# The loop turn starts and ends inside the last stage

### Which function is being tuned?

```python
x = x + _L0_conv_ref(_gn(x), ...)
x = x + _L1_conv_ref(_gn(x), ...)
x = x + _L2_conv_ref(_gn(x), L2_conv_filt_w)
x = x + _L3_conv_ref(_gn(x), ...)
return x

# inside L1, on 3 sequences of 32 channels per image, D_INNER 256, D_STATE 16, 1024 positions
def step(h, inp):
    dt_t, B_t, C_t, x_t = inp
    h = h * jnp.exp(dt_t[..., None] * A) + (dt_t * x_t)[..., None] * B_t[:, None, :]
    return (h, jnp.einsum('nds,ns->nd', h, C_t))
y = ys.transpose(1, 0, 2) + xc * D
y = y * jax.nn.silu(z)
return y @ out_proj_W.T

# the end of L3: a depthwise 3x3 on v, attention over channels, a 1x1
kf, vf = jnp.split(dwconv3x3(conv1x1(out, w_kv), w_kvconv), 2, axis=1)
outf = jnp.einsum('bhde,bhdn->bhen', attnf, vf).reshape(b, c, h, w)
return conv1x1(outf, w_projf)
```

### Which lines change?

The turn no longer holds the end of its own last unit: the last two `y` products, the last C multiplication, the skip, gate, output product and keep of unit 5 stand in the first five steps of the next turn (and once more in the block behind the loop). The second half of the 3x3 product, the addition behind it and the store of the result also stand in the next turn, in slots 0 to 9, and the loads of `x_back`, `x_kept` and `x_front` behind them. Broadcast B row, `da` and C rows of the next turn's first steps are made at the end of a turn. The other stages begin at stage 11 instead of 1, the turn has 192 slots instead of 204, and some paces change. `hs` has 4 buffers instead of 5; the setup clears six more tiles. The diff, cut (other waits change only by the shifted counts):

```diff
-NH = 5
+NH = 4
...
 def prep_pe(pe, k, between=True):
...
-    if k:
-        pe.wait_ge(S("scan_out"), k)
+    if between:
+        pe.wait_ge(S("scan_out"), k + 1)
...
+    n %= STEPS
     return n // (2 * DS), n // DS % 2, n % DS
+AHEAD = 2
+def scan_rows(sp, q):
+    first = PER * q
+    k = first // DS
+    if k and first % DS == 0:
+        sp.wait_ge(S("c_rows"), 16 * k)
+    sp.dma_start(cc[:, q % NC].rearrange("p s f -> p (s f)"),
+                 c_rows[k % 2, first % DS:first % DS + PER, :].rearrange("s f -> (s f)").unsqueeze(0)
+                 .broadcast_to([128, PER * HALF])).then_inc(S(f"c_in{q % NC}"), 16)
+def rows_in(q):
+    return 16 * (q // NC + (1 if q % NC >= AHEAD else 0))
 def scan_sync(sp):
-    for q in range(STEPS // PER):
-        first = PER * q
-        k = first // DS
-        if q >= NC:
-            yield 2 * PER * (q - NC + 1) + 1
-            sp.wait_ge(S("scan_hc"), PER * (q - NC + 1))
-        else:
-            yield 0
-        if k and first % DS == 0:
-            sp.wait_ge(S("c_rows"), 16 * k)
-        sp.dma_start(cc[:, q % NC].rearrange("p s f -> p (s f)"),
-                     c_rows[k % 2, first % DS:first % DS + PER, :].rearrange("s f -> (s f)").unsqueeze(0)
-                     .broadcast_to([128, PER * HALF])).then_inc(S(f"c_in{q % NC}"), 16)
-    yield 2 * STEPS + 1
+    for q in range(AHEAD, STEPS // PER + AHEAD):
+        yield 2 * PER * (q - NC + 1) + 1
+        sp.wait_ge(S("scan_hc"), PER * q - 3)
+        scan_rows(sp, q)
+    yield 2 * STEPS - 1
+    for q in range(STEPS // PER, STEPS // PER + AHEAD):
+        sp.wait_ge(S(f"c_in{q % NC}"), rows_in(q))
     sp.wait_ge(S("c_rows"), 16 * UNITS)
...
 def scan_pe_y(pe, n):
...
-    pe.wait_ge(S("scan_hc"), n + 1)
-    if s == 0 and n:
-        pe.wait_ge(S("scan_y_left"), n // DS)
+    if n > -2:
+        pe.wait_ge(S("scan_hc"), n + 2)
+    if s == 0:
+        pe.wait_ge(S("scan_y_left"), n // DS + 1)
...
 def scan_dve_input(dve, n):
...
-    dve.wait_ge(S("scan_bc"), n + 1)
+    if n:
+        dve.wait_ge(S("scan_bc"), n)
...
 def scan_dve_states(dve, n):
...
-    if n >= NH:
-        dve.wait_ge(S("scan_y"), n - NH + 1)
-    dve.wait_ge(S("scan_da"), n + 1)
+    if n > 1:
+        dve.wait_ge(S("scan_y"), n - 1)
+        dve.wait_ge(S("scan_da"), n - 1)
...
 def unit_end(n, lag):
     m = n - lag
-    return m // DS if m >= 0 and m % DS == DS - 1 else None
+    return m // DS if m >= -1 and m % DS == DS - 1 else None
 def scan_pe(pe, slot):
     n = slot // 2
     if slot % 2 == 0:
-        if n + BC_AHEAD < STEPS:
-            scan_pe_bc(pe, n + BC_AHEAD)
+        scan_pe_bc(pe, n + BC_AHEAD)
     else:
-        if 0 <= n - Y_LAG < STEPS:
-            scan_pe_y(pe, n - Y_LAG)
+        scan_pe_y(pe, n - Y_LAG)
         if unit_end(n, OUT_LAG) is not None:
             scan_pe_out(pe, unit_end(n, OUT_LAG))
...
 def scan_gp(pool, slot):
     n = slot // 2
     if slot % 2:
-        if n < STEPS:
+        if n < STEPS - 1:
             scan_pool(pool, n)
         if unit_end(n, GATE_LAG) is not None:
             scan_pool_gate(pool, unit_end(n, GATE_LAG))
...
 def l1b_pe(pe):
     yield 0
+    pe.wait_ge(S("scan_out"), 1)
+    pe.wait_ge(S("l3_out"), 1)
...
-    for k in range(2):
-        for t in range(K3 * K3):
-            if t % K3 == 0:
-                yield 32 + K3 * k + t // K3
-            dy, dx = t // K3, t % K3
-            ins = nc.tensor.matmul(PA[0:C, half(k)], tt[:, t, :], qp[:, dy + H // 2 * k:dy + H // 2 * (k + 1), dx:dx + W],
+    for dy in range(K3):
+        yield 32 + dy
+        for dx in range(K3):
+            t = K3 * dy + dx
+            nc.tensor.matmul(PA[0:C, half(0)], tt[:, t, :], qp[:, dy:dy + H // 2, dx:dx + W],
+                             start=(t == 0), stop=(t == K3 * K3 - 1))
+def l3_end_pe(pe):
+    for dy in range(K3):
+        yield END_AT + 2 * dy
+        for dx in range(K3):
+            t = K3 * dy + dx
+            ins = nc.tensor.matmul(PA[0:C, half(1)], tt[:, t, :], qp[:, dy + H // 2:dy + H, dx:dx + W],
                                    start=(t == 0), stop=(t == K3 * K3 - 1))
     ins.then_inc(S("l3_final"), 1)
...
-    yield 38
-    dve.wait_ge(S("l3_final"), 1)
-    nc.vector.tensor_tensor(sq[:], x_back[:], PA[0:C, :], ALU.add).then_inc(S("l3_out"), 1)
+def l3_end_dve(dve, nth=1):
+    yield END_AT + 7
+    dve.wait_ge(S("l3_final"), nth)
+    nc.vector.tensor_tensor(x_back[:], x_back[:], PA[0:C, :], ALU.add).then_inc(S("l3_out"), 1)
+def turn_sync(sp, row, new):
+    yield END_AT + 8
+    sp.wait_ge(S("l3_out"), 1)
+    sp.dma_start(out[row], x_back[:]).then_inc(S("stored"), 16)
+    yield END_AT + 9
+    sp.wait_ge(S("stored"), 16)
+    sp.dma_start(x_back[:], x_kept[:]).then_inc(S("x_back"), 16)
+    if new is not None:
+        yield END_AT + 11
+        sp.wait_ge(S("x_back"), 16)
+        sp.dma_start(x_kept[:], x_front[:]).then_inc(S("x_kept"), 16)
+        yield END_AT + 13
+        sp.wait_ge(S("x_kept"), 16)
+        sp.dma_start(x_front[:], new).then_inc(S("x_loaded"), 16)
...
-L1B_AT = 1
+END_AT = 0
+L1B_AT = 11
 L0_AT = L1B_AT + 7
 L1A_AT = L0_AT + L0_STAGES
 L2_AT = L1A_AT + 9
 L3_AT = L2_AT + L2_STAGES
 UNIT_SLOTS = 2 * DS
 PREP_AT = 2 * KEEP_LAG + 1
-SLOTS = 2 * (STEPS + KEEP_LAG)
+SLOTS = 2 * STEPS
 prep_at = [UNIT_SLOTS * k + PREP_AT for k in range(UNITS)]
-PACE = [(0, 1.1), (L0_AT, 1.05), (L0_AT + 9, 1.6), (L0_AT + 10, 0.89), (L0_AT + 14, 1.6), (L0_AT + 15, 0.73), (L0_AT + 17, 1.18),
-        (L0_AT + 21, 1.1), (L0_AT + 29, 1.47), (L0_AT + 32, 1.1), (L1A_AT, 1.1), (L2_AT, 1.76), (L2_AT + 10, 1.1), (L3_AT, 1.3),
-        (L3_AT + 7, 0.87), (L3_AT + 14, 2.08), (L3_AT + 17, 1.2), (L3_AT + 23, 1.1), (L3_AT + 32, 2.45), (L3_AT + 37, 3)]
+PACE = [(0, 1), (L1B_AT, 1.1), (L0_AT, 1.05), (L0_AT + 9, 1.6), (L0_AT + 10, 0.89), (L0_AT + 14, 1.6), (L0_AT + 15, 0.73),
+        (L0_AT + 17, 1.18), (L0_AT + 21, 1.1), (L0_AT + 29, 1.47), (L0_AT + 32, 1.1), (L1A_AT, 1.1), (L2_AT, 1.5),
+        (L2_AT + 10, 1.04), (L3_AT, 1.3), (L3_AT + 7, 0.87), (L3_AT + 14, 2.08), (L3_AT + 17, 1.2), (L3_AT + 23, 1.1),
+        (L3_AT + 32, 2)]
...
         Paced(l1a_sync(sp, False)).rest()
         Paced(prep_sync(sp, 0, False)).rest()
         sp.wait_ge(S("c_rows"), 16)
+        for q in range(AHEAD):
+            scan_rows(sp, q)
+        for q in range(AHEAD):
+            sp.wait_ge(S(f"c_in{q}"), 16)
     @block.tensor
     def _(pe):
         front("pe", pe).rest()
         Paced(prep_pe(pe, 0, False)).rest()
+        pe.wait_ge(S("prep_bc_parts"), 1)
+        scan_pe_bc(pe, 0)
+        for t in range(DT_T):
+            nc.tensor.matmul(PY[:, t, :], ident[:], hs[:, 0, t, :], start=True, stop=False)
     @block.scalar
     def _(act):
         exp_log_tables()
         front("act", act).rest()
         Paced(prep_act(act, 0, False)).rest()
+        act.wait_ge(S("prep_dt"), 1)
+        for n in range(DA_AHEAD):
+            scan_act_da(act, n)
     @block.vector
     def _(dve):
...
     with nc.Block() as block:
         @block.sync
         def _(sp):
-            sp.dma_start(x_back[:], x_kept[:]).then_inc(S("x_back"), 16)
             rows, others, prep, taps = Paced(scan_sync(sp)), beside("sync", sp), preps(prep_sync, sp), Paced(l1a_sync(sp, True))
-            rows.upto(0)
-            sp.wait_ge(S("x_back"), 16)
-            sp.dma_start(x_kept[:], x_front[:]).then_inc(S("x_kept"), 16)
-            sp.wait_ge(S("x_kept"), 16)
-            sp.dma_start(x_front[:], a["x_next"][image]).then_inc(S("x_loaded"), 16)
-            for slot in range(SLOTS + 2):
+            turn = Paced(turn_sync(sp, image, a["x_next"][image]))
+            for slot in range(SLOTS):
                 rows.upto(slot)
                 prep.upto(slot)
                 taps.upto(slot)
+                turn.upto(slot)
                 others.upto(slot)
-            others.rest()
-            sp.wait_ge(S("l3_out"), 1)
-            sp.dma_start(out[image], sq[:]).then_inc(S("stored"), 16)
-            sp.wait_ge(S("stored"), 16)
+            rows.rest()
         @block.tensor
         def _(pe):
-            others, prep = beside("pe", pe), preps(prep_pe, pe)
-            for n in range(BC_AHEAD):
-                scan_pe_bc(pe, n)
-            for slot in range(SLOTS + 2):
+            others, prep, end = beside("pe", pe), preps(prep_pe, pe), ends("pe", pe)
+            for slot in range(SLOTS):
                 scan_pe(pe, slot)
                 prep.upto(slot)
+                end.upto(slot)
                 others.upto(slot)
             others.rest()
...
         @block.gpsimd
         def _(pool):
             others, prep = beside("pool", pool), preps(prep_pool, pool)
-            for slot in range(SLOTS + 2):
+            scan_pool(pool, -1)
+            for slot in range(SLOTS):
                 scan_gp(pool, slot)
                 prep.upto(slot)
                 others.upto(slot)
...
 with nc.Block() as block:
     @block.sync
     def _(sp):
```

(100 more changed lines are left out.)

### What did one profiled run look like?

How to read it: one execution, slowest core, us unless ns; L and a number is a source line. 1 busy time by engine, 2 the same in 40 slices (tenths; PEclk the granted TensorE clock), 3 DMA queues, 4 the chain that set the end, 5 groups by cost and what they waited for, 6 DMA issues and landing times. The chain is left out here.

```text
span 17470.4 us, 145820 instructions
## 1 busy us (share of the span) xinstructions
PE 13460.8 (77%) x45110; PEld 5717.1 (33%) x45110; DVE 13773.8 (79%) x16228; ACT 9138.4 (52%) x14169; POOL 10818.9 (62%) x6179
## 2 busy tenths in 40 slices
PE   6777777777777777877777777778777778777786
PEld 3333233333333332333333333323333333333332
DVE  4788877888777888778887778887788877888875
ACT  4455555555555555555555555555555555555553
POOL 3666655666656666556666566665566665666655
PEclk8888888888888888888888888888888888888887
DMA  1121111212111211112121112111121211122111
GB/s 52 61 68 64 63 63 55 70 62 70 62 61 61 69 63 64 63 55 69 63 68 63 62 60 68 64 64 63 56 69 63 69 62 61 60 69 64 62 63 48
DMA packets 393263, 1100.01 MB, mean 63 GB/s; under 512 B 59507, under 2 KB 116597, under 8 KB 392231
## 3 DMA queue, kind: packets, MB, share of 16 engines
q1 hardware_dynamic: 392361, 1089.18, 19.2%
HBM read 930.35 MB, written 46.33 MB: 56 GB/s over the span
## 5 line engine op out<-in xcount | busy, mean ns | idle before, releaser
L814 POOL TENSOR_TENSOR hs<-hs,cc 128x1024 f32<-128x1024 f32 x3072 | 7276.5, 2370 | 3336.8 <-DVE hs L801 3212.9
L760 PE MATMUL PY<-hs,ident 128*128 128x512 f32 x12288 | 7008.0, 700 | 638.0 <-POOL hs L814 528.7
L778 ACT ACTIVATE da<-dt,neg_a 128x512 f32<-128x512 f32 x6144 | 4077.9, 713 | 5363.9 <-DVE hs L801 4514.7
L760 PEld LDWEIGHTS PY<-hs,ident 128*128 128x128 f32 x12288 | 2650.5, 222 | 3606.1 <-issue 2564.8
L788 DVE TENSOR_TENSOR PD<-u,PBB 128x512 f32<-128x512 f32 x3072 | 2126.4, 692 | 1082.8 <-PE PBB L750 925.9
L750 PE MATMUL PBB<-bc_s,sel 96*128 96x512 bf16 x3072 | 1308.5, 428 | 1476.0 <-DVE hs L801 1268.0
L789 DVE TENSOR_TENSOR PBB<-u,PBB 128x512 f32<-128x512 f32 x3072 | 2114.4, 688 | 4.7 <-issue 4.4
L810 POOL COPY carry<-hs 128x2 f32<-128x2 f32 x1536 | 337.3, 220 | 2822.2 <-DVE hs L801 2822.1
L801 DVE TENSOR_TENSOR_SCAN hs<-da,carry,PD 128x512 f32<-128x512 f32 x1536 | 1956.1, 1273 | 2.9
L801 DVE TENSOR_TENSOR_SCAN hs<-da,carry,PBB 128x512 f32<-128x512 f32 x1536 | 1926.6, 1254 | 0.0
L801 DVE TENSOR_TENSOR_SCAN hs<-da,PD 128x512 f32<-128x512 f32 x1536 | 1860.0, 1211 | 7.8 <-ACT da L778 5.1
(11 more groups left out here) (214 smaller groups left out, 16642.2 us busy)
## 6 DMA issues: line engine op xcount, KB each, us to landing
cc<-c_rows SPq DMA_DIRECT2D x1536, 512.0 KB, 3.7
work<-f_rows SPq DMA_DIRECT2D x396, 256.0 KB, 4.0
work<-xp SPq DMA_DIRECT2D x396, 54.0 KB, 1.9
f_rows<-work SPq DMA_DIRECT2D x33, 416.0 KB
st<-xn SPq DMA_DIRECT2D x99, 128.0 KB, 2.4
x_back<-x_kept SPq DMA_DIRECT2D x33, 384.0 KB, 4.1
f_rows<-work SPq DMA_DIRECT2D x33, 384.0 KB
sq<-zc SPq DMA_DIRECT2D x396, 32.0 KB, 1.9
```

The lines of the kernel that those rows point to most:

```text
L760: ins = nc.tensor.matmul(PY[:, t, :], ident[:], hs[:, n % NH, t, :], start=(s == 0), stop=(s == DS - 1))
L778: ins = nc.scalar.activation(da[:, n % NS, t, :], dt[:, t, half(hf)], ACT.Exp, scale=neg_a[:, t, s:s + 1])
L814: nc.gpsimd.tensor_tensor(hs[:, n % NH], hs[:, n % NH], cc[:, q % NC, n % PER].unsqueeze(1).broadcast_to([128, DT_T, HALF]), ALU.mult).the ...
```

### How fast was the old version?

| what | us |
|---|---|
| time, median of 3 runs (lowest to highest) | 17488.01 (17471.62 to 17493.57) |
| the profiled execution: its own time / its span | 17472.17 / 17470.4 |
| TensorE busy | 13460.8 (77%), mean granted clock 0.864 of full |
| VectorE busy | 13773.8 (79%) |
| GpSimd busy | 10818.9 (62%) |
| ScalarE busy | 9138.4 (52%) |
| L826 skip, two instructions on VectorE, at the end of a turn | 1.41 |
| L1208 last addition on VectorE, at the end of a turn | 1.19 |
| L760 four matmuls of one step, clock at full | 1.88 |

### What happened to the run time?

The kernel now needs 0.58% more time.

The changed kernel takes 17589.38 us, median of 5 runs (17565.19 to 17593.69), beside 17485.35 us of the kernel before: ratio 1.0058, 95% interval 1.0047 to 1.007. It is slower by 104 us. In the two profiled executions (17593.69 and 17472.17 us) the difference is 121.5 us: 3.3 us in each of 32 turns, and 17 us outside them.

The account below looks back on a forecast made before the run. Where the change acts, only the turn's own end was taken to bound the kernel. Gains of 9 us a turn, 290 us in 32 turns, against 20 us behind the loop, gave 17220 us, range 17030 to 17430.

Parts of the forecast that it names:

- The boundary between two turns: From a turn's last scan to the next turn's first: the next scan was to start 13.4 us earlier.
- the 5.8 assumed: At the turn's end: 5.8 us from the keep to the next VectorE work, taken to stay after the change.
- 3.3 us of moved VectorE work: Skip, keep and last addition, 1.4 + 0.7 + 1.2 us of VectorE a turn, moved and not removed.
- an estimated 4 us of waits: First steps of a turn: VectorE's skip waits for TensorE's tap groups and products at a low clock, 4 us lost.
- The tap groups that left the turn's end: Three of six tap groups leave the turn's end, where TensorE is busy throughout: about 3 us back a turn.
- The unit's end, which stands once more behind the loop: Behind the loop, once: the unit's end stands there again and costs 20 us.
- The lost fifth state buffer: Costs nothing, since the input product already waits behind that y product in TensorE's order.
- The sum, 9 us a turn: Per turn: 13.4 - 3.3 - 4 + 3 = 9 us gained, 290 us in 32 turns.
- the way to a slower kernel: Other stages ten slots later meet unit preparations elsewhere: 10 us more waits a turn, near 17530 us; slower at 0.09.

### Why the forecast of a gain was wrong

The main cause: the other stages (window attention L0, the end and beginning of L1, the involution L2, L3) were placed ten slots later between the 96 steps of the scan, closing up to four slots towards L3's end, and there VectorE, the busiest engine, lost more time. With only these places put into the old kernel, it took 17841.5 us, 370 us more than before (ratio 1.0217, 1.02 to 1.0234). The turn's new start and end gave back 252 of them, the difference to the changed kernel's 17589.4, and what is left is the measured loss of 104 us (the kernel before had a median of 17471 us beside the one run and 17485 beside the other, hence 118 by subtraction). The 252 hold for these places only: with the paces of before, the delay alone cost the old kernel 409 us (17880.5), the changed kernel took 17514.6, and the new ends were worth 366.

- **The boundary between two turns was to get 13.4 us shorter.** Right: from the last scan of a turn to the first of the next it went from 23.6 to 8.2 us, 15.4 less. GpSimd's last multiplication but one did close the turn, and the barrier took 4.8 us to VectorE's next work instead of the 5.8 assumed.
- **3.3 us of moved VectorE work and an estimated 4 us of waits were to be paid in the first steps.** Right: against the old turn with the same places, the first eight steps grew from 32.2 to 40.3 us, 8.2 (7.6 as the mean of 31 turns, of which 3.4 are VectorE's work and 4.3 its idle time). The first group of six tap matmuls took 5.33 us and the next 2.80. That follows the granted clock: it was 0.50 in the stretch of the first group, the level of 1.2 GHz, after TensorE had been idle 8.2 us, and 1.00 in that of the second. The Trainium skill (TensorE: Matmul & The Clock Gate, part 1) has the lower clock as the state after idleness, which activity releases; this trace agrees.
- **The tap groups that left the turn's end were to give 3 us back.** Not seen: against the same places, steps 8 to 92 came out 1.2 us longer (475.2 beside 474.0; as means of 31 turns 0.7 shorter), and all that was saved in the last four steps (15.3 us) is the boundary.
- **The unit's end, which stands once more behind the loop, was to cost 20 us.** About right: of the 121.5 us between the profiled executions, 17 lie outside the 32 turns.
- **The lost fifth state buffer was to cost nothing.** Right: with four buffers alone the old kernel took 17466.85 us, ratio 1.0 (0.999 to 1.0009).
- **The sum, 9 us a turn, held no term for the later places.** This is the step that failed: the later places were put at nothing in the sum. The turn's ends were worth 252 / 32 = 7.9 us, near the sum; the missing term was 370 / 32 = 11.6 us against it. The forecast did name it, as the way to a slower kernel at 10 us a turn, and gave all slower outcomes a chance of 0.09, with no row to support so little.

Where the loss lies is seen from the mean lengths (us) of 31 turns, cut at the starts of steps 0, 8, 32, 64 and 92 and at the next turn's first scan:

| steps | old | old, new places | changed | changed, paces of before | old, ten slots later | old, L0 five slots later | changed, L0 five slots later |
|---|---|---|---|---|---|---|---|
| 0 to 8 | 33.5 | 32.3 | 39.9 | 39.8 | 32.3 | 45.7 | 53.1 |
| 8 to 32 | 158.1 | 160.2 | 159.8 | 159.9 | 160.5 | 157.7 | 156.6 |
| 32 to 64 | 152.8 | 165.1 | 164.0 | 156.2 | 155.5 | 156.5 | 158.1 |
| 64 to 92 | 152.9 | 150.2 | 151.0 | 156.5 | 154.6 | 153.6 | 155.3 |
| 92 to next | 36.9 | 37.8 | 22.5 | 22.9 | 43.5 | 38.3 | 22.5 |
| turn | 534.0 | 545.5 | 537.2 | 535.4 | 546.5 | 551.8 | 545.6 |

In the last two columns L1's end is also pressed into fewer slots. With the new places the growth stands in steps 32 to 64, 12.3 us in the old kernel and 11.2 in the changed one. In the old kernel 9.8 of the 12.3 are idle time of VectorE and 2.4 busy time, so it is not work that merely crossed a cut; the waits that grew most there are those for TensorE's broadcast row (3.3 us a turn) and for its `PY` sum (2.1). TensorE's mean granted clock in these steps was 0.85 in the old kernel, 0.81 with the new places and 0.85 in the changed kernel with the paces of before. Whether the lower clock made VectorE wait or followed from the waits was not separated.

Over the whole run, in the old kernel with the new places, VectorE was busy 145 us more for the same work and idle 221 us more. Two lines of VectorE stand out. Both stand in steps 8 to 32, which became only 2.1 us longer, as other waits there fell (that of `u<-PB,bc_s` for ScalarE from 335 to 171 us in all). So they show how a shift makes two pieces of work meet, but the turn's net growth lies behind them. The first is the keep of a unit, which adds its output product: it waited 230 us longer in all. By the pace table, the four blocks of small attention products stand at slots 37, 38, 39 and 41, around unit 0's output product at 39, where they had stood at 27, 28, 30 and 31. In the timeline of the changed kernel, TensorE and VectorE:

```profile
8892.66 5.30 PE L428 MATMUL PA<-work 32*32 32x16 f32 x96
8898.42 5.30 PE L428 MATMUL PA<-work 32*32 32x16 f32 x96
8903.65 3.78 PE L778 MATMUL PY<-hs,ident 128*128 128x512 f32 x4
8907.36 2.35 PE L787 MATMUL PB<-dtw,w_out 128*32 128x512 f32 x4
...
8909.82 0.68 DVE L862 TENSOR_TENSOR ym<-ym,PB 32x512 f32<-32x512 f32 x1 [7.57 <-PE PB L787]
```

The keep waits 7.57 us for the output product behind two such blocks, and behind a `PY` group of 3.78 us that takes 1.88 with the clock at full. The second line: the four additions to `x_front` per image took 193 us in all instead of 71. The same timeline, VectorE and GpSimd:

```profile
8976.28 2.34 POOL L835 TENSOR_TENSOR hs<-hs,cc 128x1024 f32<-128x1024 f32 x1
...
8976.63 5.96 DVE L549 TENSOR_TENSOR x_front<-x_front,zc 96x256 f32<-96x256 f32 x4
8978.59 2.58 POOL L716 TENSOR_TENSOR u<-dt,xc 128x1024 f32<-128x1024 f32 x1
```

In the old kernel the same four took 2.14 us with no GpSimd work beside them. In the changed kernel 64 of the 132 additions took over 2.3 us, each with GpSimd work beside it, and the other 68, with none beside them, 0.6 us. The Trainium skill (SBUF — State Buffer, "Who interferes with whom") says that a VectorE instruction with two SBUF inputs contends with a GpSimd instruction that reads SBUF, that the shared port pair is an exclusive lock, and that the order of issue decides who is blocked; this trace agrees, single additions of up to 2.7 us instead of 0.6 where GpSimd had begun first.

Removing both meetings did not bring the time back. With L0 five slots later instead of ten and the paces of before behind it, both lines fell (400 to 127 us, 193 to 71), 12 us a turn together, but steps 8 to 92 came out only 4.8 us shorter than in the changed kernel, and the kernel took 17857 us, 268 more: L1's end, pressed into fewer slots, made the first eight steps 13.2 us longer. Closing up less in the 5x5 stage (L2) gave 75 us (17514.6), since steps 32 to 64 fell by 7.8 us a turn and steps 64 to 92 grew by 5.5. Which places would let the new ends show their gain was not found; that such places exist is open, and so is how the 370 us divide among all the meetings.

### What carries over to other kernels?

When work is interleaved slot by slot in fixed orders, a change at the seam that moves everything else is two changes: price the shift by listing at which slots the heavy blocks land, before and after, beside the products and the GpSimd work that the busiest engine waits for. Test it by putting only the new places into the old kernel; that run costs one edit and splits gain from loss, for those places: with others the same new ends were worth 182 to 366 us instead of 252. Then look in which steps the turn became longer before a growing line is called the cause: here the two lines that grew by 230 and 123 us stood in steps that grew by 2.1 us a turn. And change the delay and the pacing one at a time: ten slots cost 409 us, and five slots with a tighter L1 542, but of these 17.8 us a turn 12.3 stood in the eight steps that were tightened.

### What did the runs show of the hardware?

The four additions in the changed kernel, by line (ns of one, shortest, median and longest):

```profile
L549 DVE TENSOR_TENSOR x_front<-x_front,zc x132: 576/618/2705, 133.0 to 17044.3; 96x256 f32<-96x256 f32 x132
```

This addition with both inputs in SBUF has a median of 0.6 us and reached 2.7 us beside GpSimd work of 2.34 and 2.58 us, while a multiplication with one input in PSUM (L808 in the changed kernel) kept its mean of 692 ns in both kernels, though GpSimd was busy 61% of the time. A placement that shifts the first kind of instruction against GpSimd changes an engine's busy time, not only its waits: with the new places in the old kernel, VectorE's went from 13773.8 to 13919.2 us for the same instructions, and 122.7 of these 145.4 us are these additions.
